# An mLSTM cross attention on one core: decay matrix from one short product per tile, with its terms spread by transfers

### What does this kernel compute?

```python
def reference(...):
    ...
    def _L1_xattn_ref(q, k, v, Wi_w, Wi_b, Wf_w, Wf_b, gn_w, gn_b):
        import jax, jax.numpy as jnp
        import numpy as np
        DIM = 128
        HEADS = 8
        HEAD_DIM = DIM // HEADS
        TAU = HEAD_DIM ** 0.5
        BS, SEQ = (1, 256)
        bs, seq, dim = q.shape
        gate_in = jnp.concatenate([q, k, v], axis=-1)
        itilde = jnp.einsum('bsd,hd->bhs', gate_in, Wi_w) + Wi_b[None, :, None]
        ftilde = jnp.einsum('bsd,hd->bhs', gate_in, Wf_w) + Wf_b[None, :, None]
        csum = jnp.cumsum(jax.nn.log_sigmoid(ftilde), axis=-1)
        Fmat = csum[..., :, None] - csum[..., None, :]
        mask = jnp.tril(jnp.ones((seq, seq), dtype=bool))
        F_act = jnp.where(mask, Fmat, -jnp.inf)
        Dtilde = F_act + itilde[..., None, :]
        max_d = jnp.max(Dtilde, axis=-1, keepdims=True)
        D = jnp.exp(Dtilde - max_d)
        qh = q.reshape(bs, seq, HEADS, HEAD_DIM).transpose(0, 2, 1, 3)
        kh = k.reshape(bs, seq, HEADS, HEAD_DIM).transpose(0, 2, 1, 3)
        vh = v.reshape(bs, seq, HEADS, HEAD_DIM).transpose(0, 2, 1, 3)
        Ctilde = jnp.einsum('bhid,bhjd->bhij', qh, kh) * D / TAU
        maxit = jnp.maximum(jnp.abs(jnp.sum(Ctilde, axis=-1, keepdims=True)), jnp.exp(-max_d))
        Htilde = jnp.einsum('bhij,bhjd->bhid', Ctilde, vh) / (maxit + 1e-06)
        x = Htilde.transpose(0, 2, 1, 3).reshape(bs * seq, HEADS, HEAD_DIM)
        mean = jnp.mean(x, axis=-1, keepdims=True)
        var = jnp.var(x, axis=-1, keepdims=True)
        xn = (x - mean) / jnp.sqrt(var + 1e-05)
        out = xn.reshape(bs * seq, DIM) * gn_w + gn_b
        return out.reshape(bs, seq, DIM)

    ...
    x = x + jnp.tanh(g_xattn[0]) * _L0_xattn_ref(_layernorm(x, axis=-1), ctx_1024, ctx_1024, L0_xattn_Wq, L0_xattn_Wk, L0_xattn_Wv, L0_xattn_Wo)
    x = x + jnp.tanh(g_ffn[0]) * _L0_ffn_ref(_layernorm(x, axis=-1), ...)
    x = x + jnp.tanh(g_xattn[1]) * _L1_xattn_ref(_layernorm(x, axis=-1), ctx_1024, ctx_1024, L1_xattn_Wi_w, L1_xattn_Wi_b, L1_xattn_Wf_w, L1_xattn_Wf_b, L1_xattn_gn_w, L1_xattn_gn_b)
    x = x + jnp.tanh(g_ffn[1]) * _L1_ffn_ref(_layernorm(x, axis=-1), L1_ffn_weight_int8, L1_ffn_weight_scale, L1_ffn_bias)
    return x
```

### What does the change do?

- The decay exponents are made transposed, keys on the partitions. The gate values of half the tiles (16 tiles x 8 heads = 128 rows, two sequences of 64 along the free axis) are transposed, and VectorE makes the running sum and the running maximum with scans. Each value is split into three bf16 terms.
- One product per tile, of 96 rows and 512 columns in bf16, then gives the shifted exponents: 64 constant rows carry the causal mask, the rest the terms and their selectors. The constant parts are filled by transfers within the core, and the terms go to DRAM in one transfer per half and come back in nine.
- The exponential reads that product directly; the row maximum, the subtraction, the transposes with their copy and the diagonal are gone. Queries are masked in place of keys: two heads by ScalarE, two by GpSimd. The value products have 64 rows and 48 columns, 16 per tile; each overwrites what the one before wrote beyond its own 17 columns.
- The exponential of the stabiliser is taken at the start of the pipeline, not behind it. Scores take turns in two PSUM buffers. The pipeline is shorter, and TensorE's loop is unrolled 8 times.
- Products whose output is not used are put ahead of three waits of TensorE: in the table inversion of the token mixture, ahead of the expert quads, and between the gates and the mLSTM pipeline.

```diff
...
+HALF = NT // 2
+DUPS = 4
+TERMS = 3
+ROW_M = SEQ
+ROW_A = ROW_M + TERMS * SPT
+ROWS_IN = 3 * P // 4
+SPREADS = TERMS * (SPT + 1)
+VCOLS = 48
...
+        rhs_all = w12[:, :].bitcast(BF16).rearrange("p (t n) -> p t n", t=NT)
+        lhs_all = inner_all[:, 0:NT * P // 2].bitcast(BF16)
...
-            def dup_load(t, par):
-                seen(sp, S["vb16_ready"], t - 1)
-                for g in range(2):
-                    sp.dma_start(ctx_dup[g * SEQ:(g + 1) * SEQ, par, :, :],
-                                 ctxd_v[bass.ds(t, 1), :, :, :].rearrange("a i s d -> i (a s) d")
-                                 ).then_inc(dup_loaded[par], 16)
+            def dup_load(t, par, slot):
+                seen(sp, S["vb16_ready"], t + 1 - DUPS)
+                sp.dma_start(ctx_dup[:, slot, :], ctx_v[bass.ds(t, 1), :, :].rearrange("a p d -> p (a d)")
+                             ).then_inc(dup_loaded[slot], 16)
+            def spread(g):
+                sp.wait_ge(filled[g], FILL0 + 32)
+                sp.wait_ge(S["gate_step"], SPLIT(g))
+                sp.dma_start(am_d[g, :, :, :, :, :].rearrange("p j b s n -> p (j b s n)"),
+                             terms[:, g, :, :, :].rearrange("p j b n -> p (j b n)")).then_inc(am_kept, 16)
+                sp.wait_ge(am_kept, STORED[1] + 16 * (g + 1))
+                t_ = slice(g * HALF, (g + 1) * HALF)
+                for j in range(TERMS):
+                    for k in range(SPT):
+                        row = ROW_M + SPT * j + k
+                        sp.dma_start(rhs_all[row:row + 1, t_, :].rearrange("o t (h n) -> o (t h) n", n=SEQ),
+                                     am_d[g, :, j, 1, k, :].unsqueeze(0)).then_inc(am_spread[g], 16)
+                    sp.dma_start(lhs_all[ROW_A + MH * j:ROW_A + MH * (j + 1), g * HALF * P:(g + 1) * HALF * P]
+                                 .rearrange("h (t c) -> h t c", c=P),
+                                 am_d[g, :, j, 0, :, :].rearrange("(t h) s n -> h t (s n)", h=MH)).then_inc(am_spread[g], 16)
...
-            pipeline(sp, [(0, dup_load)])
+            def fill_rhs(g):
+                sp.dma_start(rhs_all[0:ROWS_IN, g * HALF:(g + 1) * HALF, :],
+                             rhs_const[0:ROWS_IN, :, :].rearrange("p h n -> p (h n)").unsqueeze(1)
+                             .to_broadcast([ROWS_IN, HALF, MH * SEQ])).then_inc(filled[g], 16)
+            def fill_lhs(g):
+                sp.dma_start(lhs_all[0:ROWS_IN, g * HALF * P:(g + 1) * HALF * P].rearrange("p (t c) -> p t c", c=P),
+                             lhs_const[0:ROWS_IN, :].unsqueeze(1).to_broadcast([ROWS_IN, HALF, P])).then_inc(filled[g], 16)
+            fill_rhs(0)
+            for t in range(DUPS):
+                dup_load(t, t % 2, t)
+            sp.wait_ge(S["rows_ps"], NB)
+            fill_lhs(0)
+            fill_lhs(1)
+            fill_rhs(1)
+            spread(0)
+            spread(1)
+            with sp.Fori(1, NT // DUPS, 1) as turn:
+                for u in range(DUPS):
+                    dup_load(turn * DUPS + u, u % 2, u)
...
+                fresh(pool.memset(v17[:, :, :], 1.0))
+                fresh(pool.memset(again[:, 0, :], 1.0))
+                fresh(pool.memset(again[:, 1, :], 0.0))
+                for s_ in range(SPT):
+                    fresh(pool.memset(again[:, 0, s_ * SEQ:s_ * SEQ + 1], 0.0))
+                    fresh(pool.memset(again[:, 1, s_ * SEQ:s_ * SEQ + 1], NEG))
+                fresh(pool.memset(lhs_const[:, :], 0.0))
+                for s_ in range(SPT):
+                    part = lhs_const[:, s_ * SEQ:(s_ + 1) * SEQ]
+                    select(part, [[-1, SEQ]], 0, 1, ALU.not_equal, 1.0)
+                    for j in range(TERMS):
+                        select(part, [[0, SEQ]], -(ROW_M + SPT * j + s_), 1, ALU.not_equal, -1.0)
+                fresh(pool.memset(rhs_const[:, :, :], 0.0))
+                select(rhs_const[:, :, :], [[0, MH], [1, SEQ]], 0, -1, ALU.is_ge, NEG)
+                select(rhs_const[:, :, :], [[0, MH], [0, SEQ]], SEQ - 1, -1, ALU.is_ge, 0.0)
+                for j in range(TERMS):
+                    select(rhs_const[:, :, :], [[-1, MH], [0, SEQ]], -(ROW_A + MH * j), 1, ALU.not_equal, 1.0)
...
-            def query_copy(t, par):
+            def operands(t, par, slot):
+                pool.wait_ge(dup_loaded[slot], (t - slot) * (16 // DUPS) + DUP0 + 16)
+                seen(pool, S["o_ready"], ATT["m"] + t + 1 - DUPS)
                 seen(pool, S["scores_ready"], ATT["m"] + t - 1)
-                pool.tensor_copy(qts[:, par, :], h_t[:, bass.ds(t * P, P)]).then_inc(S["qcopy_ready"], 1)
-            def vbd16_step(t, par):
-                pool.wait_ge(dup_loaded[par], arrived(t, par, 32))
-                seen(pool, S["o_ready"], ATT["m"] + t - 1)
-                pool.tensor_tensor(vbd16[:, par, :, :, 0:MHD].rearrange("p s h d -> p (s h) d"),
-                                   ctx_dup[:, par, :, :].rearrange("p s (h d) -> p (s h) d", d=MHD),
-                                   vmask16[:, :, :], ALU.mult).then_inc(S["vb16_ready"], 1)
-            def adiag_step(t, par):
-                seen(pool, S["a_ready"], t - 1)
-                pool.tensor_tensor(adiag[:, par, :, :],
-                                   avec[:, bass.ds(t, 1), :].rearrange("p a h -> p (a h)").unsqueeze(2).to_broadcast([P, MH, SEQ]),
-                                   delta[:, :, :], ALU.mult).then_inc(S["adiag_ready"], 1)
+                pool.tensor_tensor(km16[:, par, :, 2:4, :],
+                                   h_t[:, bass.ds(t * P, P)].rearrange("p (s k) -> p s k", s=SPT).unsqueeze(2)
+                                   .to_broadcast([P, SPT, 2, SEQ]),
+                                   kmask4[:, 2:4, :].unsqueeze(1).to_broadcast([P, SPT, 2, SEQ]), ALU.mult)
+                pool.tensor_copy(qts[:, par, :], ctx_t[:, bass.ds(t * P, P)]).then_inc(S["qcopy_ready"], 1)
+                pool.tensor_copy(v17[:, slot, 0:MH * (MHD + 1)].rearrange("p (h d) -> p h d", h=MH)[:, :, 0:MHD], ctx_dup[:, slot, :].rearrange("p (h d) -> p h d", d=MHD)
+                                 ).then_inc(S["vb16_ready"], 1)
...
-            pool.wait_ge(S["avec_ready"], 1)
-            pipeline(pool, [(6, vbd16_step), (2, query_copy), (0, adiag_step), (10, gain)])
+            pipeline(pool, [(0, operands, DUPS), (6, gain)])
...
+            def softplus(g):
+                part = gtmp[:, g * HALF:(g + 1) * HALF, :]
+                act.wait_ge(S["gate_link"], g + 1)
+                nc.scalar.activation(part, part, ACT.Exp).then_inc(S["gexp_ready"], 1)
+                act.wait_ge(S["gexp_ready"], g + 1)
+                nc.scalar.activation(part, part, ACT.Ln, bias=1.0).then_inc(S["gln_ready"], 1)
             x_copy(0)
             m_norm(2)
             row_std(CH_M1, NT // 2, NT)
-            for g in range(1, NB):
+            for g in range(1, NB - 2):
                 x_copy(g)
-            act.wait_ge(S["gate_link"], 1)
-            nc.scalar.activation(gtmp[:, :, :], gtmp[:, :, :], ACT.Exp).then_inc(S["gexp_ready"], 1)
-            act.wait_ge(S["gexp_ready"], 1)
-            nc.scalar.activation(gtmp[:, :, :], gtmp[:, :, :], ACT.Ln, bias=1.0).then_inc(S["gln_ready"], 1)
-            def keys(t, par):
+            softplus(0)
+            x_copy(NB - 2)
+            x_copy(NB - 1)
+            softplus(1)
+            def queries(t, par):
                 seen(act, S["scores_ready"], ATT["m"] + t - 1)
-                for h in range(4):
-                    i = nc.scalar.activation(km16[:, par, :, h, :], ctx_t[:, bass.ds(t * P, P)].rearrange("p (s k) -> p s k", s=SPT),
+                for h in range(2):
+                    i = nc.scalar.activation(km16[:, par, :, h, :], h_t[:, bass.ds(t * P, P)].rearrange("p (s k) -> p s k", s=SPT),
                                              ACT.Copy, scale=kmask4[:, h, 0:1])
                 i.then_inc(S["kbd_ready"], 1)
             def decay_exp(t, par):
-                act.wait_ge(S["shifted_ready"], ATT["m"] + t + 1)
+                if isinstance(t, int) and t == 1:
+                    act.wait_ge(S["mt_ps"], 2)
+                    nc.scalar.activation(csum[:, :, :].rearrange("p t h -> p (t h)"), ps_v[:, 2 * P:4 * P], ACT.Exp, scale=-1.0
+                                         ).then_inc(S["emd_ready"], 1)
+                act.wait_ge(S["a_ready"], t + 1)
                 seen(act, S["ctil_ready"], t - 1)
-                nc.scalar.activation(probs[:, par, 0:512], shifted[:, par, 0:512], ACT.Exp).then_inc(S["d_ready"], 1)
-            def evac_ctil(t, par):
-                act.wait_ge(S["pt_ready"], ATT["m"] + t + 1)
-                nc.scalar.copy(probs_t[:, par, 0:512], (ps_a, ps_x)[par][:, :]).then_inc(S["pts_ready"], 1)
+                nc.scalar.activation(probs[:, par, 0:512], ps_t[:, par * 512:(par + 1) * 512], ACT.Exp).then_inc(S["d_ready"], 1)
             def copy_col(t, par):
                 act.wait_ge(S["cent_ready"], t + 1)
```

(190 more changed lines are left out.)

44 lines of the change are left out of this document (24 added, 20 removed).

### Where does the old version spend its time?

One profiled execution on the slowest core, in us unless ns is written; L12 is line 12 of the kernel. 1 busy time (PEld: TensorE's weight loads), 2 busy tenths in 40 slices (PEclk: granted clock), 3 DMA queues, 4 the chain that ended last, 5 costly groups with the idle time before them and its releaser, 6 DMA issues.

```text
span 1146.0 us, 30341 instructions
## 1 busy us (share of the span) xinstructions
PE 943.4 (82%) x9773; PEld 718.5 (63%) x9773; DVE 813.1 (71%) x1980; ACT 746.9 (65%) x1888; POOL 585.5 (51%) x783
## 2 busy tenths in 40 slices
PE   3999989899997259999649989974999998799803
PEld 2677767676776149999626666663777777455401
DVE  4499999899986856666468999768222226689896
ACT  2577777788884447777538888853655553688725
POOL 6355545455654035555388998522333330488615
PEclk9799999999998559999859999986999999899955
DMA  5000022000000112222210100700000000011102
GB/s 134 11 15 14 14 96 65 2 2 0 0 1 22 53 27 67 64 64 67 48 42 25 28 23 23 220 1 1 0 0 0 0 0 11 10 47 43 40 0 74
DMA packets 48754, 38.77 MB, mean 34 GB/s; under 512 B 5977, under 2 KB 41285, under 8 KB 48693
## 3 DMA queue, kind: packets, MB, share of 16 engines
q1 hardware_dynamic: 43788, 28.88, 8.7%
q0 software_dynamic: 4320, 8.86, 3.1%
q10 hardware_dynamic: 584, 0.26, 0.1%
HBM read 29.13 MB, written 8.85 MB: 33 GB/s over the span
## 4 chain that ended last, share of the span: by engine, by line
PE 50%; ACT 15%; DVE 12%; issue 8%; POOLq 7%; POOL 4%; SPq 2%; DMA 1%; DVEq 1%; ACTq 0%
PE ps_s L1119 10%; PE ps_o L1119 10%; PE ps_t L1203 8%; PE ps_t L1119 6%; PE ps_a L1119 5%; POOLq L749 5%; PE ps_v L1119 5%; ACT work L874 3%; POOL work L750 2%; ACT shared L865 2%; ACT xcts L840 2%; ACT probs_t L882 1%; POOLq L739 1%; PE ps_v L1223 1%; ACT L874 1%
## 5 line engine op out<-in xcount | busy, mean ns | idle before, releaser
L683 POOL TENSOR_TENSOR shared<-kts,kmask 128x512 f32<-128x512 f32 x192 | 240.4, 1274 | 173.3 <-ACT qts L858 83.6
L882 ACT COPY probs_t<-ps_t 128x1024 f32<-128x1024 f32 x96 | 97.2, 1012 | 66.2 <-PE ps_t L1203 66.2
L711 POOL DMA_INDIRECT xg<-x_rows,row_from x71 | 76.4, 1077 | 117.4 <-DVE row_from L1741 52.4
L1573 DVE TENSOR_REDUCE rowmax<-ps_s 128x16 f32<-128x1024 f32 x96 | 116.8, 1217 | 21.5 <-PE ps_s L1119 20.8
L1119 PE MATMUL ps_s<-shared,qts 64*64 64x512 f32 (+1 forms) x1024 | 125.7, 563 | 0.0
L1576 DVE TENSOR_TENSOR work<-ps_s,rowmax 128x1024 f32<-128x1024 f32 x96 | 117.6, 1225 | 3.3
L1203 PE MATMUL ps_t<-ident,work 128*128 128x128 f32 x768 | 105.2, 282 | 14.2 <-ACT work L874 12.7
L1119 PE MATMUL ps_o<-shared,probs_t 128*64 128x18 f32 x3072 | 107.7, 213 | 7.6 <-ACT probs_t L882 7.6
L1119 PEld LDWEIGHTS ps_o<-shared,probs_t 128*64 128x64 f32 x3072 | 98.1, 139 | 20.1 <-ACT probs_t L882 10.1
L1203 PEld LDWEIGHTS ps_t<-ident,work 128*128 128x128 f32 x768 | 87.8, 144 | 23.5 <-ACT work L874 23.4
L874 ACT ACTIVATE work<-work 128x1024 f32<-128x1024 f32 x96 | 100.9, 1051 | 1.4 <-DVE work L1576 1.2
(11 more groups left out here) (384 smaller groups left out, 2361.1 us busy)
## 6 DMA issues: line engine op xcount, KB each, us to landing
y_rows<-work SPq DMA_DIRECT2D x71, 64.0 KB, 1.6
w<-in_L_ffn_e_w_dram SPq DMA_DIRECT2D x2, 2048.0 KB, 11.1
ctx_dup<-in_ctx_dram SPq DMA_DIRECT2D x64, 64.0 KB, 2.3
x_res<-in_x_dram SPq DMA_DIRECT2D x4, 512.0 KB, 6.7
ctx_in<-in_ctx_dram SPq DMA_DIRECT2D x32, 64.0 KB, 1.8
x_rows<-h_all SPq DMA_DIRECT2D x1, 2048.0 KB, 10.1
out_dram<-x_res SPq DMA_DIRECT2D x16, 128.0 KB, 1.8
xg<-x_rows,row_from POOLq DMA_INDIRECT x71, 2.6
```

Of the source, the lines that this page charges most:

```text
L683: i = pool.tensor_tensor(km[:, par, g, :, :], kts[:, par, g:g + 1, :].to_broadcast([P, 8, SEQ]), kmask[:, :, :], ALU.mult)
L711: pool.indirect_dma_start(xg[:, t % XBUFS, :], None, x_d, bass.IndirectOffsetOnAxis(row_from[:, t:t + 1], 0)).then_inc(xg_loaded[t % XBUFS ...
L882: nc.scalar.copy(probs_t[:, par, :], ps_t[:, :]).then_inc(S["pts_ready"], 1)
L1573: V.tensor_reduce(rowmax[:, par, :], s3, AXX, ALU.max).then_inc(S["max_ready"], 1)
```

### How fast was the old version?

| what | value |
|---|---|
| median of 3 runs | 1161.52 us (1153.66 to 1165.95) |
| profiled execution, its own time | 1147.89 us |
| span of the profiled execution | 1146.0 us, mean granted clock 0.906 |
| busy over the span | PE 82%, DVE 71%, ACT 65%, POOL 51% |
| mLSTM gates, from 960 to 988 us | PE mostly busy up to 980 |
| mLSTM pipeline over tiles, from 987.8 to 1085.8 us | PE 9.8 to 10.0 of every 10 us from 995 to 1075, clock 1.00 |
| busy in 1035 to 1045 us | PE 9.85, DVE 9.04, ACT 8.58, POOL 8.20 |
| head norms, update of x and row norms, from 1086 to 1124 us | DVE 7.2 to 9.7 of every 10 us, clock 0.50 |
| int8 product and stores, from 1124 us to the end | clock 0.50 |

### Did it help?

Faster: a run takes 3.0% less time than it did.

The change made the kernel faster: 1125.17 us (median of 4 runs, 1120.98 to 1126.92) against 1160.22 us (4 runs, 1153.66 to 1165.95) before. The ratio is 0.9698, 95% interval 0.9645 to 0.975: about 35 us less, 29 to 41 by the interval. The span of the profiled execution is 1125.2 us, its mean granted clock 0.916.

A forecast was written before the change was run, and what follows sets the result against it. TensorE was taken to bound the mLSTM pipeline. Its end 25 us earlier (later start included), 2 us from the tail and 3 from products without use sum to 30: 1161.5 - 30 = 1131 us, range 1115 to 1147.

The forecast's parts named there:

- The steady loop: mLSTM pipeline, 32 tiles: TensorE 1.6 to 2.1 us, ScalarE and GpSimd 1.8 each, some 2.0 us per tile, 64 us.
- The surcharge for three close engines: mLSTM steady loop: three engines near 1.8 us make some 2.0 us per tile.
- The fill of 4 us: mLSTM pipeline: 4 us of fill on top of 64 us for the tiles.
- The later start: Ahead of the mLSTM pipeline: waiting for scans, splits and ten dependent transfers puts the first decay product 5 us later.
- The tail: After the pipeline: the exponential of the stabiliser and its table load leave, 2 us saved.
- Products without use: Low clock ahead of expert quads and at pipeline's start: unused products there and in the inversion give perhaps 3 us.
- The way to the other side: Value products not overlapping, TensorE over 2.5 us per tile, terms' spread 15 us late: no gain, near 1166; slower 0.03.

### Why was the prediction right?

The change was forecast to save 30 us, at 1131 us with a range of 1115 to 1147; the kernel took 1125.17 us against 1160.22, 35 us less. What the stages and the runs give adds up to about 33 us: 34 for the pipeline over the 32 tiles, 0.4 for the tail, 3 to 4 for the products whose output is not used, less 5 to 6 for the later start of the pipeline. This is within the interval of 29 to 41.

**The main cause** is TensorE's work per tile in the mLSTM pipeline, which held the stage before and holds it after. A tile took 2.93 us and takes 1.87; the pipeline of 32 tiles lasted 98.1 us (97.3 in a second trace) and lasts 63.8. From start to start the decay exponents took 1.17 us, 0.95 of it an f32 product, and take 0.31 as one bf16 product. Transposes of 0.50 us are gone, the scores take 0.49 in place of 0.65, and the value products take 1.04 in place of 0.59. Two things go with it:

- The other engines had to be relieved as well. With only the decay product made cheap in the old kernel (bf16 in place of f32) the time was 1155.59 us against 1158.50, ratio 0.9984 (0.9945 to 1.0024), and the pipeline took 91.8 us: TensorE then idled a fifth of the time, with VectorE busy 9.15 of 10 us. The new form also takes the row maximum and the subtraction off VectorE and a copy off ScalarE.
- TensorE's clock had to rise to 2.4 GHz in the pipeline. It was 0.50 of that at the pipeline's first products in the trace of the kernel after too, and 1.00 some 6 us later. With value products of 17 columns instead of 48, three of four runs took 1165 to 1176 us, and in the traced one the granted clock was 0.50 over the whole pipeline, 3.23 us per tile; the fourth took 1117.1 us with a mean clock of 0.923, and has no trace. With 17 columns and two products without use added per tile all four runs took 1185 to 1193 us (before: 1160.72), the traced one again at 0.50.

Point by point:

- *The steady loop.* The forecast put TensorE at 1.6 to 2.1 us per tile, ScalarE and GpSimd at 1.8, and a tile at 2.0 because three engines so close would hinder one another. TensorE is 1.87 us and never idle, ScalarE is busy 1.58 and GpSimd 1.61 of it. That the value products overlap was right: they take 1.04 us, inside the 0.7 to 1.2 that were put. The surcharge for three close engines was not there, and ScalarE and GpSimd were put 0.2 us too high; 32 x 0.13 = 4 us of the difference between forecast and result come from this term. The fill of 4 us was right: 63.8 - 32 x 1.87 = 4.0.
- *The later start.* Forecast 5 us, measured 5 to 6: from the last expert product of the stage ahead to the first decay product 45.6 us against 39.6 and 40.8 in two traces. With each gate value split into one bf16 term in place of three, which leaves out four of the five split steps and six of the nine transfers back from DRAM per half, the stretch between gates and pipeline shrank by 4.3 to 5.7 us (one trace), so this is nearly all of it.
- *The tail.* Forecast 2 us for the stabiliser's exponential and its table load; measured 0.4 (59.7 us from the last value product to the end, against 60.2 and 60.1). The chain after the last tile goes through the squares of that tile and small VectorE steps, eight before and seven after; the exponential of 0.42 us ran beside them, and the step that is gone is VectorE's sum ahead of it. The table load of 1.28 us did not leave: it belongs to the square root of the head norms, is there before and after, and is hidden both times. So this step was wrong, and its 2 us were worth 0.4.
- *Products without use.* Forecast 3 us for products whose output is not used, in the table inversion, ahead of the expert products of the sequence mixture and ahead of the pipeline. With all of them taken out the loop of the token mixture took 147.7 us instead of 145.1 to 146.3 and the stretch with the expert products 158.2 instead of 156.4, 3 to 4 us in all, and the kernel took 1129.31 us. All of it comes from the first two groups. The third gives nothing: the clock is 0.50 at the pipeline's first product with it and without it, and 3.7 us of waiting for the transfers lie between it and the pipeline.
- *The way to the other side.* The forecast named value products that do not overlap and a spread of the terms that ends 15 us late. Neither came. What did turn the gain into a loss, in runs with narrower value products, is the clock inside the pipeline, of which the forecast said nothing.

TensorE was 10.00 of 10 us busy in the traces of both kernels with 17 columns while the clock stayed at 0.50. The Trainium skill, page "TensorE: Matmul & The Clock Gate", section "What's actually happening", says that the throttled state is the default and activity releases it. The traces agree for the waits: the clock was 0.50 after the pipeline, where TensorE has nothing to do, and with 48 columns it rose in the first 6 us of the pipeline. They also show that instructions back to back are not enough: 17 columns stayed at 0.50 for over 100 us. On the cost of the narrow products, section "Wait — 56ns, not 53.3ns?" of that page says that matmuls start no closer than about 25 ns however few columns they have. The trace agrees as far as it goes: 48 columns take 1.04 / 32 = 33 ns each at the full clock; at the half clock 17 and 48 columns cost the same, 56 and 58 ns.

What stays open: why the clock rose with value products of 48 columns and in the traces with 17 did not, with or without products put in beside them; how one of the runs with 17 columns came to 1117.1 us; and what made the second self-attention, which the change leaves alone, take 182 us in one execution and 199 in another of the same program.

### What carries over to other kernels?

When several engines stand within a tenth of each other, price a new form by what it takes off every one of them: one cheaper product was worth some 6 us of this pipeline and no difference in time that ten runs could tell, the whole form 34 us. When a loop is made of many narrow products, read the granted clock of the loop after each change of shape, since here three of four runs with 17 columns in place of 48 took 40 to 51 us more, with the clock at 1.2 GHz in the one traced. Compare two traces stage by stage before crediting a change with the difference of their spans.

### What did the runs show of the hardware?

- A pipeline in which TensorE shows no idle time can run at the granted clock 0.50 from end to end: 70 of 70 us busy with value products of 17 columns, and 80 of 80 us with fillers added, against 1.00 with 48 columns.
- The 32 value instructions of a tile (64 rows, 64 output rows) cost the same with 17 columns and 48 at the half clock: 1.79 and 1.84 us.
- Small transfers on one queue are dear by their number: with three terms nine transfers of 16 or 32 KB per half were issued at about 0.57 us each. Six of them left out, and four split steps with them, the stretch to the first decay product was 4.3 to 5.7 us shorter.
- One program without any edit took 182.2 us in one stage in one execution and 198.5 in another.
